# Zeros behind the first ten projection products of the layers

**Profile.** How to read it: one execution, slowest core, us unless ns; L and a number is a source line. 1 busy time by engine, 2 the same in 40 slices (tenths; PEclk the granted TensorE clock), 3 DMA queues, 4 the chain that set the end, 5 groups by cost and what they waited for, 6 DMA issues and landing times.

```text
span 444.2 us, 11654 instructions; the slowest of 8 cores (425.9 to 444.2 us)
## 1 busy us (share of the span) xinstructions
PE 418.6 (94%) x4220; PEld 294.1 (66%) x4220; DVE 317.9 (72%) x782; ACT 306.3 (69%) x690; POOL 288.1 (65%) x279
## 2 busy tenths in 40 slices
PE   8888999999999999999999999999999999998995
PEld 4453467677777767676767676676777667666773
DVE  3893868676767675758786877878696787877543
ACT  4358443567666676768787877778787777876565
POOL 7795889656565656565765668686666868665300
PEclk9999888888888888889999999999999999999999
DMA  5991550323624423634425373336625133150500
GB/s 95 263 307 33 95 91 6 60 38 55 185 41 103 105 40 60 180 61 105 87 37 109 132 143 82 64 65 173 115 80 96 31 69 67 29 97 4 96 1 18
DMA packets 94062, 39.08 MB, mean 88 GB/s; under 512 B 82104, under 2 KB 92086, under 8 KB 93238
## 3 DMA queue, kind: packets, MB, share of 16 engines
q1 hardware_dynamic: 93574, 37.82, 38.9%
q10 hardware_dynamic: 432, 0.52, 0.9%
HBM read 18.21 MB, written 0.20 MB: 41 GB/s over the span
## 4 chain that ended last, share of the span: by engine, by line
PE 78%; ACT 8%; issue 3%; DVE 2%; POOL 0%; ACTq 0%; DVEq 0%; POOLq 0%
PE tile L899 23%; PE tile L911 13%; PE tile L955 9%; PE tile L970 9%; PE pm_a L992 9%; PE pm_a L1021 5%; PE pm_b L1038 3%; ACT pT L1261 2%; PE tile L949 2%; PE pm_a L998 2%; PE pm_b L1021 2%; PE pm_b L1009 1%; ACT xs L1277 1%; ACT squares L1227 1%; DVE mid L1594 1%
## 5 line engine op out<-in xcount | busy, mean ns | idle before, releaser
L899 PE MATMUL tile<-wqkv,xs 128*128 128x512 f32 x228 | 123.1, 641 | 1.7 <-ACT xs L1207 0.9
L1802 POOL TENSOR_TENSOR squares<-squares 128x512 f32<-128x512 f32 x76 | 76.1, 1002 | 65.5 <-ACT squares L1227 62.5
L1809 POOL TENSOR_TENSOR rot<-rot,root 128x512 f32<-128x512 f32 x76 | 76.9, 1042 | 51.7 <-DVE root L1532 51.6
L1791 POOL TENSOR_TENSOR rot<-rot,rot_sin 128x512 f32<-128x512 f32 x76 | 94.6, 1273 | 2.7 <-DVE rot_sin L1498 2.7
L1486 DVE TENSOR_TENSOR rot<-tile,table 128x512 f32<-128x512 f32 x76 | 52.0, 686 | 34.0 <-ACT squares L1227 29.9
L1498 DVE TENSOR_TENSOR rot_sin<-tile,table 128x256 f32<-128x256 f32 x152 | 56.5, 414 | 0.1
L899 PEld LDWEIGHTS tile<-wqkv,xs 128*128 128x128 f32 x228 | 38.8, 203 | 17.9 <-issue 13.7
L911 PEld LDWEIGHTS tile<-square,probs 128*128 128x128 f32 x304 | 36.1, 146 | 21.2 <-issue 15.0
L911 PE MATMUL tile<-square,probs 128*128 128x128 f32 x304 | 46.3, 289 | 2.7 <-ACT probs L1248 1.0
L911 PEld LDWEIGHTS tile<-square,rot 128*128 128x128 f32 x304 | 38.3, 152 | 13.2 <-issue 9.7
L911 PE MATMUL tile<-square,rot 128*128 128x128 f32 x304 | 46.0, 289 | 1.0 <-ACT attnT L1268 0.7
(11 more groups left out here) (150 smaller groups left out, 702.5 us busy)
## 6 DMA issues: line engine op xcount, KB each, us to landing
vwin<-vtok SPq DMA_DIRECT2D x114, 128.0 KB, 2.9
wqkv<-in_wqkv SPq DMA_DIRECT2D x6, 1536.0 KB, 9.0
vwin<-vtok SPq DMA_DIRECT2D x76, 64.0 KB, 2.2
wo<-in_wo SPq DMA_DIRECT2D x6, 512.0 KB, 4.5
w<-in_w SPq DMA_DIRECT2D x6, 341.0 KB, 3.2
scales<-in_scales SPq DMA_DIRECT2D x1, 768.0 KB
w<-in_w SPq DMA_DIRECT2D x12, 64.0 KB
x<-in_x SPq DMA_DIRECT2D x4, 128.0 KB, 5.5
```

The costliest lines, as they stand in the source:

```text
L899: pe.matmul(dst[:, c * 512:(c + 1) * 512], xs1[:, n % 2, :], wqkv[:, layer % 2, k * INNER + c * 512:k * INNER + (c + 1) * 512], start=True ...
L1791: pool.tensor_tensor(r, r, rot_sin[:, k, heads_of(half), :, :].rearrange("p h a d -> p (h a d)"), ALU.add)\
L1802: pool.tensor_tensor(kept_part, kept_part, added_part, ALU.add).then_inc(S[f"{use}_folded"], 1)
L1809: pool.tensor_tensor(r, r, bcast(root[:, n % 2, heads], 2, DH), ALU.mult)\
```

**Old kernel.**

| | us |
|---|---|
| median of 3 runs | 449.33 |
| lowest, highest | 446.21, 477.37 |
| the profiled execution | 445.95 |
| its span, slowest core (core 3) | 444.2 |
| its spans over the cores | 425.9 to 444.2 |
| TensorE busy in it, products | 418.6 (94%) |
| VectorE, ScalarE, GpSimd busy | 317.9, 306.3, 288.1 |

**Computes.**

```python
x = x + layernorm(linear_attention(layernorm(x), Wq, Wv, ...))
h = layernorm(x)
for i in range(6):
    qkv = shift_tokens(h) @ Wqkv[i]          # 128 -> 3 x 1024
    q, k, v = split(qkv)                     # q, k: l2 norm, scale, rotary
    h = local_attention(q, k, v) @ Wo[i] + h
    h = ffn(layernorm(shift_tokens(h)), W1[i], W2[i]) + h
x = x + layernorm(h)
```

**Modification.** Behind each of the ten projections two products of zeros are issued into `pm_b`; the filler behind the tenth has 4 products in place of 11, and comes on top of the tenth's two. Nothing else differs: the same order, the same waits, the same work on data.

```diff
             project(0, 1, "k", 0)
+            keep_awake(pe, kept, pm_b[:, :], 2)
             project(0, 1, "k", 1)
+            keep_awake(pe, kept, pm_b[:, :], 2)
             project(0, 0, "q", 0)
+            keep_awake(pe, kept, pm_b[:, :], 2)
             project(0, 0, "q", 1)
+            keep_awake(pe, kept, pm_b[:, :], 2)
             project(0, 2, "v", 0)
+            keep_awake(pe, kept, pm_b[:, :], 2)
             project(0, 2, "v", 1)
+            keep_awake(pe, kept, pm_b[:, :], 2)
             project(1, 1, "k", 0)
+            keep_awake(pe, kept, pm_b[:, :], 2)
             project(1, 1, "k", 1)
+            keep_awake(pe, kept, pm_b[:, :], 2)
             project(1, 0, "q", 0)
+            keep_awake(pe, kept, pm_b[:, :], 2)
             project(1, 0, "q", 1)
-            keep_awake(pe, kept, pm_b[:, :], 11)
+            keep_awake(pe, kept, pm_b[:, :], 2)
+            keep_awake(pe, kept, pm_b[:, :], 4)
             turn_k(0, 0)
             turn_k(0, 1)
             project(1, 2, "v", 0)
```

**Forecast.** Four cores losing 18 us to a 0.81 clock, with TensorE the bound there, set the time. Without the fall: 426.3 + 0.3 offset + 2.3 for zeros = 428.9, plus 1.75 around the span = 430.7 us; range 428 to 452.

**Outcome.** Faster: a run takes 3.3% less time than it did.

| | before | changed |
|---|---|---|
| median, us | 447.77 (4 runs) | 431.91 (4 runs) |
| lowest, us | 445.63 | 431.76 |
| profiled execution, span | 445.95, 444.2 | 432.05, 430.2 |

The ratio is 0.967 (95% interval 0.9645 to 0.9695): 3.3% faster. The forecast was 430.7 us. The change took 432.05, 432.25, 431.76 and 431.77 us here; in a later run of the same kernel (`after_again`, expected 431 to 432 beside 446) it took 431.09 and 430.86 beside 446.17, ratio 0.964 (interval 0.9571 to 0.9709).

A forecast was written before the change was run, and what follows sets the result against it.

The forecast's parts named there:

- the sum: Whole kernel: core 0's 426.3 us, start offset 0.3, zeros 2.3 give 428.9; 1.75 around the span gives 430.7.
- Price of the zeros: Start, blocks 0 and 1: pair 0.43 us at full clock; q0 of block 1 and turn_k 2.3 us later.
- ScalarE and VectorE hide the delays of block 0's k and q: Block 0: k and q products late by 0.43 to 1.29 us, yet VectorE's rotations still end at 46.40.
- Rival 1: Start: clock falls all the same or a little later, zeros costing 2.9 us; 448.8 us, chance 0.40.
- The step: Block 0's six gapless f32 products bring the 0.81 clock; pairs of zeros prevent it, 444.2 span becoming 428.9.
- does less work on data: From 38 us on: 0.87 us of data then 0.43 of zeros, about the loop pairs' load, so the clock holds.
- the loop's pairs safe: Loop: densest stretch found, two projections of 1.88 us between up and down products, recurs each block and the clock holds.
- no fall: All cores: clock stays up, forecast 430.7 us, chance 0.47.
- the same fall: Start: the old low-clock stretch comes again, 447 to 452 us, chance 0.40.
- the marks on the way: Signs of being right: q0 of block 1 near 48.8, turn_k near 53.7 after 1.5 us idle, spans near 429.
- the narrow range of 428 to 434: Whole kernel without a fall: from fillers wholly hidden (428.4) to 4.1 us cost plus idle (432.5 to 434).
- Rival 2: Loop: low clock lasts longer, 466.7 us with one more stretch, 479 if held to the end; chance 0.10.

The follow-up runs named there:

- `f32_again`: Kernel before plus one f32 128x256 product on data behind each of block 0's first five projections, 11 fillers in the gap: 448.51 us beside 446.17, ratio 1.004.
- `last_four`: Kernel before plus pairs of zeros behind block 1's four projections only, 4 in the gap: 446.26 and 446.36 us beside 445.94.
- `real_fill`: The change with each pair of zeros replaced by bf16 products on random weights, gap's four still zeros: 430.99 us beside 445.94 before, ratio 0.9667.
- `first_six`: Kernel before plus pairs of zeros behind block 0's six projections only, 11 in the gap: 430.03 us beside 445.94, ratio 0.9652.
- `no_idle`: Kernel before plus three zero products ahead of the first projection, none between, 11 in the gap: 446.95 us beside 446.16.
- `one_break`: Kernel before plus four zero products behind block 0's fourth projection only, 11 in the gap: 446.84 us beside 446.17, all ten fell.

**Why the prediction was right, point by point.**

**Where the time was.** The 0.81 on four cores was the whole gain: 17.9 us of 444.2, or 17.6 without the 0.3 by which core 3 starts late. Of them 2.3 were given back to zeros and 1.3 lost to short stretches at 1.2 GHz, for which the sum had no term; 14.0 are left between the two spans (444.2, 430.2). The forecast was 0.966 of the profiled execution; the two profiled executions stand at 0.969 (432.05, 445.95).

**Price of the zeros.** Right: pair 0.43 us (38.72 to 39.16: 0.44), q0 of block 1 late by 2.4 (2.3 forecast), first transposes by 2.30 (2.3), idle ahead of them 1.29 (1.5), after which the clock stayed at 1.00. The spans of the cores at clock 0.997 or more say the same, 428.5 beside 426.1 to 426.3. That ScalarE and VectorE hide the delays of block 0's k and q held: rot_sin ends at 46.4 in both. Rival 1's 2.9 us at 0.81 is about right too, as far as two parts tell: `f32_again`, with fillers as long as pairs behind block 0 only, is 2.3 us above its kernel before, and in `last_four`, with pairs behind block 1 only, core 3 has its first transposes 14.67 us after the first projection, 0.9 later than the 13.76 of before.

**The clock.** The step was that six gapless products with data bring the fall and that the pairs take it away. The first half held on the two chips that fall (41 of 41 executions of the kernel before), not on the third (0 of 19). The second half's reason was mis-put. I argued that TensorE then "does less work on data". `real_fill` has no zeros between its projections, in as gapless a stream, and does not fall. What is left is that f32 fillers on data do not break the run and bf16 ones do. The prediction also called the run of six the longest of its kind and the loop's pairs safe; `last_four` shows that the loop can bring a fall too. The Trainium skill (TensorE: Matmul & The Clock Gate, Part 1: The HAM clock gate) says that zero operands do not trip the limiter. The clock of 1.00 with fillers of zeros agrees, but zeros were not needed, since fillers on random weights did as well.

**How much of it was luck.** The forecast gave no fall a chance of 0.47 and the same fall 0.40, and its range of 428 to 452 held both, so that the time lies in it says little. What speaks for the working are the marks on the way: the places of q0 and of the transposes, and 431.91 in the narrow range of 428 to 434. That the comparison was made on a chip that falls was luck: where the kernel before takes 430.3 the change would have cost its 2.2 us.

**What the prediction put together and the runs took apart.** It took the ten pairs as one means against the fall. `first_six` shows that the four behind block 1 cost 0.8 to 0.9 us and bring nothing.

**Rivals.** Rival 1 (it falls all the same) did not come about, but stood close: a single break leaves it. Its fear of a fall later in the loop, with eight cores in step, did not come true in the profiled execution of the change (no core's mean clock is under 0.993); that it is not empty is shown by cores 4 and 5 of `last_four`. Rival 2 (held nearly to the end, 479) has the size of the one execution of 481.3 us, with four cores at 0.82; no trace of it was kept, so its cause stays open. That the fall depends on the chip was in no rival: on one chip of those used the kernel before ran at 430.3, and there the change has nothing to win.

**A better version.** Two variants keep the clock for less, read from the spans of the cores at clock 0.997 or more beside those of before on the same chip. The change costs 2.3 us (428.55, 426.3), the pairs behind block 0 alone 1.5 (427.6, 426.1), one product behind each of the six 0.3 (426.6, 426.3). In the time of the program the short stretches at 1.2 GHz blur this (430.86 to 432.25 for the change, 429.82 to 431.05, and 430.28 and 431.64). The last one rests on two executions without a fall, the pairs on four.

**What to carry to other kernels.**

Look at the granted clock of every core before anything else: 0.81 on some cores from the first long run of f32 products to 161 us later cost 4% here. Break such a run with short bf16 products that nothing reads (one of 0.22 us behind each f32 product was enough in two executions of three here, two behind each in four of four) and place them where readers are late anyway; waits in their place cost 10 us here. Measure on more than one chip, because the same kernel may not fall on another.

**What the runs showed that I had not expected.**

- The fall at the start belongs to a pair of cores (2 and 3, 6 and 7), not to the chip or a die: single executions show one pair low and the other at 1.00 (one of `no_idle` has 0.931 and 0.926 on cores 2 and 3 and 1.000 and 0.999 on 6 and 7), and cores 0 and 1 stay at 1.0 while 2 and 3 are low. The Trainium skill (TensorE: Matmul & The Clock Gate, Part 1: The HAM clock gate) has the limiter take the whole die; these clocks differ, and the measurement decides. Pairs 0, 1 and 4, 5, each with a core whose block 0 is zeros, fell rarely: cores 0 and 1 in one of nine executions of `f32_again` (445.9 and 446.5 us at 0.926), cores 4 and 5 late in `last_four`. Whether the zeros in block 0 are the reason was not tried.
- The fall comes 4.4 to 6.6 us after the first projection (`last_four`, `f32_again`, before, `one_break`, `no_idle`: 4.4, 5.1, 5.2, 6.2, 6.6), lasts 160 to 161 us on core 3 (before, and `last_four`) and ends while TensorE is busy.
- One chip never fell in 19 executions of the kernel before; two others fell in all 41.
